# Gate sums and head means taken along in another stage, weights quantised in halves, rows passed from SBUF

### Which function is being tuned?

```python
# layer 0, attention: v = ctx @ Wv.T + bv for each sequence, and softmax(q k / 16) @ v
# layer 0, feed-forward: weights in blocks of 32, s = max|w| / 7, w = clip(round(w / s), -8, 7) * s
# layer 1, memory: q = layernorm(x); k = v = ctx
if_in = jnp.concatenate([q, k, v], axis=-1)
ig = jnp.einsum('bsf,hf->bsh', if_in, igate_w) + igate_b      # 4 heads
fg = jnp.einsum('bsf,hf->bsh', if_in, fgate_w) + fgate_b
cs = jnp.cumsum(log_sigmoid(fg), axis=2)
log_D = where(ltr, cs - swapaxes(cs_shift), -inf) + swapaxes(ig)
D = exp(log_D - max(log_D))
C = (qh @ kh.T / 8) * D
h = C / (max(abs(sum(C)), exp(-max_log_D)) + EPS) @ vh
h_norm = (h - mean(h)) / sqrt(var(h) + LN_EPS)                # mean over the 64 of a head
```

### What was edited?

- Attention of layer 0: the value weights get 12 further columns, 8 gate weights for the context and 4 that give minus the head mean; each value product runs over 268 columns, ScalarE copies the 12 sums of each token into a tile `sums` that stays in SBUF. Two value chunks use two PSUM banks. Max and reciprocal go to SBUF, not PSUM.
- Weight quantisation runs in two halves of 128x768 each, spread over more sequences, and placed ahead of VectorE's wait for the high half of the turned probabilities.
- Down product: context loads, head means, centring and the store of values are gone; the loads are in another order.
- Gate stage: only x is multiplied, with x as the stationary operand and 8 gate columns moving, 12 products a sequence; sums stay in PSUM and are added to `sums`, and four transposes turn them into rows. One of two normalisations of a sequence runs on ScalarE. The 8-bit weights are loaded earlier and turned to integers in the loop; keys, queries and values of the first three sequences are loaded in the loop.
- The rows of sequences 0 and 1 go from SBUF to SBUF; the others go through DRAM as before, and this store is waited for in the memory stage.
- Memory stage: values are loaded from a host-laid context with a column of ones; ScalarE centres them, eight activations of 128x64 a sequence.

```diff
-    EVERY, SCALED, DIVIDED, ROUNDED, MULTIPLIED, TURNED = 8, 1, 4, 4, 7, 8
+    EVERY, SCALED, DIVIDED, ROUNDED, MULTIPLIED, TURNED = 7, 2, 4, 6, 9, 11
+    PIECES = 2
...
+                def values(n, c):
+                    for h in range(DH):
+                        for t, (i, j) in enumerate(TERMS):
+                            mm = nc.tensor.matmul(ps_v[:, c * 512:c * 512 + VX], ctxp[n % 2][i][:, h * S + c * P:h * S + (c + 1) * P],
+                                                  Wvx[j][:, h * VX:(h + 1) * VX], start=h + t == 0, stop=h == DH - 1 and t == 2)
+                    return mm
...
+                    if on(n - 1):
+                        act.wait_ge(v_ready, n)
+                        a.activation(k.sums[:, :].rearrange("p (c t s h) -> p c t s h", c=SC, t=3, h=NH1)[:, :, :, n - 1, :], ps_sums,
+                                     ACT.Copy).then_inc(sums_kept, 1)
...
+                def w4_divide(i, at):
+                    pool.wait_ge(s4_step, 4 * (i + 1))
+                    whole = blocks(piece(w4[i], at))
+                    pool.tensor_tensor(whole, whole, spread(piece(inv4[i], at)), ALU.mult).then_inc(w4_divided, 1)
...
+                        if due(n, SCALED, 2):
+                            w4_scales(*due(n, SCALED, 2))
+                        if due(n, ROUNDED, 3):
+                            w4_round(*due(n, ROUNDED, 3))
                         dve.wait_ge(pTh_ready, n + 1)
...
-                    for s in range(c * SEQ, (c + 1) * SEQ):
-                        sp.wait_ge(centred, 2 * (s + 1))
-                        sp.dma_start(k.valD[s], vp[s % 2][:, :]).then_inc(v_stored[s % 2], 16)
-                        if s + CRING < k.NB:
-                            sp.dma_start(ctx[s % CRING][:, :], k.ctxN[s + CRING]).then_inc(ctx_loaded[s % CRING], 16)
...
-                    for c in range(SC):
-                        pool.tensor_tensor(heads(vp[s % 2], c)[:, :, 0:DH1], ctx_heads(ctx[s % CRING], c), mean_heads(vmean[s % MEANS], c),
-                                           ALU.subtract).then_inc(centred, 1)
...
+    DIRECT = 2
...
+        if n < self.DIRECT:
+            sp.dma_start(k.AT[i][0:3 * NH1, :], k.ap[rows, :].rearrange("h (r s) -> h r s", r=3)).then_inc(self.am_loaded[i], 16)
+            for r in range(3):
+                sp.dma_start(k.MV[i][3 * NH1 + r:3 * NH1 + r + 1, :].rearrange("o (h s) -> o h s", h=NH1),
+                             k.mp[rows, r * S:(r + 1) * S]).then_inc(self.am_loaded[i], 16)
+            return
...
                     sp.dma_start(k.xpD[s], xp[i][:, :]).then_inc(stored[i], 16)
-                    sp.wait_ge(g_ready, s + 1)
-                    sp.dma_start(k.gD[s], g[i][:, :]).then_inc(stored[i], 16)
...
-                scan.load(sp)
...
+                memory.arguments(sp, 0)
                 scan.store(sp)
-                sp.wait_ge(scan.stored, 32)
-                sp.wait_ge(rows_step, ROWS)
-                memory.arguments(sp, 0)
...
+                def project(s):
+                    pe.wait_ge(xl_ready, s + 1)
+                    for c in range(SC):
+                        out = of_gates(ps_g[s // CUT])[:, c, :, s, :]
+                        for h in range(DH):
+                            for t, (i, j) in enumerate(TERMS):
+                                mm = nc.tensor.matmul(out, part(xp[s % RING], i)[:, h * S + c * P:h * S + (c + 1) * P],
+                                                      Wp[j][:, h * N8:(h + 1) * N8].rearrange("p (t n) -> p t n", t=2),
+                                                      start=h + t == 0, stop=h == DH - 1 and t == 2, skip_group_check=True)
                     mm.then_inc(projected, 1)
...
+                for s in range(k.NB):
+                    if s + 2 < k.NB:
+                        turn(s + 2)
+                    project(s)
+                pe.wait_ge(sums_ready, 2)
+                for t, name in ((1, "f"), (0, "i")):
+                    for c in range(SC):
+                        at = (3 * c + t) * P
+                        mm = nc.tensor.transpose(scan.gate[name][:, c * P:(c + 1) * P], k.sums[:, at:at + P], k.ident[:, :])
+                    mm.then_inc(scan.sums_turned, 1)
...
+                for s in range(k.NB):
+                    high(s)
+                    if s + 2 < k.NB:
+                        normalise(s + 2)
+                    if s in INTEGERS:
+                        ints.integers(act, *INTEGERS[s])
                 scan.warm_table(act)
-                ints.integers(act, 0)
                 scan.scalar(act)
-                ints.integers(act, 1)
...
+                def centre(n):
+                    act.wait_ge(v_loaded[n % RING1], 16 * (n // RING1 + 1))
+                    for c in range(SC):
+                        for h in range(NH1):
+                            head = cols(va[n % RING1], (c * NH1 + h) * VW, DH1)
+                            s_.activation(head, head, ACT.Identity, bias=cols(k.sums, ((c * 3 + 2) * NB + n) * NH1 + h, 1)).then_inc(centred, 1)
+
                 decay(0, 0)
                 for n in range(NB + 1):
                     if on(n):
                         decay(n, 1)
                         decay(n, 2)
+                        centre(n)
```

More of the change, by code:

```diff
@@ L213, in turning, with due, piece @@
             return (i, at // 2) if 0 <= i < 3 and at % 2 == 0 else None
-        def due(n, first):
+        def due(n, first, count=1):
             i, at = divmod(n - first, EVERY)
-            return i if 0 <= i < 3 and at == 0 else None
+            return (i, at) if 0 <= i < 3 and at < count else None
+        def piece(t, at):
+            size = t.shape[1] // PIECES
+            return t[:, at * size:(at + 1) * size]
         def sources(i, g):
@@ L223, in sources @@
             return [(at % across) * down * P + at // across * P for at in range(g * GROUP, (g + 1) * GROUP)]
-        Wkp, less, Wvp = [parts() for _ in range(3)]
+        Wkp, less, _ = [parts() for _ in range(3)]
         less = less[0][:, 0:P]
+        VX = D + EXTRA
         Bq, Bk, gbv = ph.sb("bq", [P, DH]), ph.sb("bk", [P, DH]), ph.sb("gate_bv", [P, D])
@@ L372, in _ @@
                         wait(pe, v_ready, n)
-                        rows(ps_v, ctxp[n % 2], Wvp, range(1))
+                        wait(pe, sums_kept, n)
+                        values(n, 0)
                     if on(n + 1):
@@ L376, in _ @@
                     if on(n):
-                        rows(ps_v, ctxp[n % 2], Wvp, range(1, SC)).then_inc(v_done, 1)
+                        values(n, 1).then_inc(v_done, 1)
                     if on(n + 2):
@@ L510, in _ @@
                 pool.memset(zero[:, :], 0.0).then_inc(zeroed, 1)
+                for t in Wvx:
+                    pool.memset(by_half(t)[:, :, D + N8:VX], 0.0).then_inc(mean_w_ready, 1)
+                pool.wait_ge(mean_w_ready, 2)
+                for head in range(NH1):
+                    h, top = divmod(head, 2)
+                    pool.memset(by_half(Wvx[0])[top * DH1:(top + 1) * DH1, h, D + N8 + head:D + N8 + head + 1], -1.0 / DH1).then_inc(mean_w_ready, 1)
+                pool.wait_ge(mean_w_ready, 2 + NH1)
                 pool.wait_ge(zeroed, 1 + len(fixed))
@@ L1718, in __init__ @@
         R = self.R
-        self.gi, self.gf, self.li, self.lf, self.f, self.e, self.cs, self.a, self.m, self.ra, self.rm, self.ones = (
-            ph.sb(f"scan_{n}", [R, S]) for n in ("gi", "gf", "li", "lf", "f", "e", "cs", "a", "m", "ra", "rm", "ones"))
-        self.ap, self.mp = (ph.sb(f"scan_{n}", [R, 3 * S], BF16) for n in ("a_parts", "m_parts"))
+        self.gate = {}
+        self.f, self.e, self.cs, self.a, self.m, self.ra, self.rm, self.ones = (
+            ph.sb(f"scan_{n}", [R, S]) for n in ("f", "e", "cs", "a", "m", "ra", "rm", "ones"))
+        self.ap, self.mp = k.ap, k.mp
         self.Bi, self.Bf, self.warm = (ph.sb(f"scan_{n}", [R, 1]) for n in ("bi", "bf", "warm"))
@@ L1725, in __init__ @@
                                           "m_rest"))
+        ph.sems.remove(self.stored)
+        k.rows_stored = self.stored
+        self.sums_turned = ph.sem("scan_sums_turned")
     def third(self, t, i):
@@ L1734, in load_biases @@
         sp.dma_start(self.Bi[:, :], self.bi).then_inc(self.i_loaded, 16)
-    def load(self, sp):
-        for at, dst, sem in ((1, self.gf, self.f_loaded), (3, self.lf, self.f_loaded), (0, self.gi, self.i_loaded), (2, self.li, self.i_loaded)):
-            sp.dma_start(dst[:, :], self.k.gD[:, at * NH1:(at + 1) * NH1, :]).then_inc(sem, 16)
     def store(self, sp):
@@ L1936, in phase_gate_projections @@
+    CUT = 24
+    MAXIMA = {10 + 2 * i + at: (i, at) for i in range(2) for at in range(2)}
+    INTEGERS = {15 + 4 * i + at: (i, at) for i in range(2) for at in range(4 - 2 * i)}
+    with Phase(k, "gates") as ph:
+        W = ph.sb("w", [P, DH * N8])
+        Wp = [ph.sb(f"w_{part}", [P, DH * N8], F16) for part in ("high", "low")]
```

(90 more changed lines are left out.)

271 lines of the change are left out of this document (131 added, 140 removed).

### What did one profiled run look like?

How to read it: one execution, slowest core, us unless ns; L and a number is a source line. 1 busy time by engine, 2 the same in 40 slices (tenths; PEclk the granted TensorE clock), 3 DMA queues, 4 the chain that set the end, 5 groups by cost and what they waited for, 6 DMA issues and landing times. The chain is left out here.

```text
span 1667.1 us, 26717 instructions; the slowest of 8 cores (1655.5 to 1667.1 us)
## 1 busy us (share of the span) xinstructions
PE 1422.5 (85%) x9608; PEld 941.4 (56%) x9608; DVE 1262.2 (76%) x2289; ACT 934.3 (56%) x1483; POOL 502.3 (30%) x634
## 2 busy tenths in 40 slices
PE   7888797999999699959987489996977899775698
PEld 5677675455444244448874268784434687444455
DVE  4888887799799979967767558886997866575643
ACT  4666674777578768886824533444853342365321
POOL 4766762000000000015543047775463001004000
PEclk9999998999999899979999789997998898998799
DMA  6532121333355456688958869992600000000000
GB/s 192 159 109 70 58 77 47 144 152 127 126 173 185 161 176 191 188 276 277 296 185 274 233 147 184 196 204 63 213 1 26 14 15 2 0 1 26 1 1 26
DMA packets 105987, 208.15 MB, mean 125 GB/s; under 512 B 13184, under 2 KB 50944, under 8 KB 104832
## 3 DMA queue, kind: packets, MB, share of 16 engines
q1 hardware_dynamic: 105856, 206.44, 42.6%
HBM read 132.94 MB, written 73.40 MB: 124 GB/s over the span
## 5 line engine op out<-in xcount | busy, mean ns | idle before, releaser
L1104 PE MATMUL q4b_ps_u<-X,wuT_high 128*128 128x512 f16 x384 | 115.6, 383 | 4.6 <-PEq L72 2.4
L1104 PE MATMUL q4c_ps_u<-X,wuT_high 128*128 128x512 f16 x384 | 114.2, 379 | 1.0 <-PEq L72 1.0
L1104 PE MATMUL q4a_ps_g<-X,wgT_high 128*128 128x512 f16 x384 | 114.7, 380 | 0.0
L2237 ACT ACTIVATE mlstm_E<-mlstm_ps_a 128x512 f32<-128x512 f32 x96 | 57.2, 596 | 35.2 <-PE mlstm_ps_a L2172 19.8
L319 PE MATMUL att_ps_o<-uq 128*128 128x256 f16 x384 | 52.1, 290 | 28.3 <-issue 28.3
L1104 PE MATMUL q4b_ps_u<-X,wuT_low 128*128 128x512 f16 x192 | 73.4, 383 | 0.0
L1104 PE MATMUL q4a_ps_g<-X,wgT_low 128*128 128x512 f16 x192 | 72.9, 379 | 0.0
L1104 PE MATMUL q4c_ps_u<-X,wuT_low 128*128 128x512 f16 x192 | 72.8, 379 | 0.0
L1696 PE MATMUL q4d_ps_d<-wdT_high,q4d_o 128*128 128x256 f16 x384 | 66.6, 279 | 6.5 <-DVE q4d_o L1631 6.5
L1596 POOL TENSOR_TENSOR q4d_vp<-q4d_ctx,q4d_vmean 128x256 f32<-128x256 f32 x64 | 48.7, 785 | 64.7 <-DMA values<-q4d_vp 38.5
L1104 PEld LDWEIGHTS q4b_ps_u<-X,wuT_high 128*128 128x128 f16 x384 | 36.1, 98 | 55.9 <-DVE umax L1359 11.9
(11 more groups left out here) (717 smaller groups left out, 4552.7 us busy)
## 6 DMA issues: line engine op xcount, KB each, us to landing
memory_keys<-ctx_parts SPq DMA_DIRECT2D x64, 256.0 KB, 5.4
units<-q4a_gate SPq DMA_DIRECT2D x24, 512.0 KB, 2.7
q4b_gate<-units SPq DMA_DIRECT2D x24, 512.0 KB, 4.2
units<-q4b_gate SPq DMA_DIRECT2D x24, 512.0 KB, 4.9
q4c_prod<-units SPq DMA_DIRECT2D x24, 512.0 KB, 4.3
units<-q4c_prod SPq DMA_DIRECT2D x24, 512.0 KB, 5.2
q4d_o<-units SPq DMA_DIRECT2D x24, 512.0 KB, 6.7
values<-q4d_vp SPq DMA_DIRECT2D x32, 260.0 KB, 4.3
```

Source lines behind the costliest of these rows:

```text
L1104: mm = nc.tensor.matmul(out[:, b * TB:(b + 1) * TB], weights[:, h * H0 + j * P:h * H0 + (j + 1) * P], xp[:, (part * DH + h) * TB:(part * D ...
L2237: s_.activation(E[at % ERING][:, :], ps_a[at % 2][:, :], ACT.Exp).then_inc(e_ready, 1)
```

### How fast was the old version?

| what | value |
|---|---|
| time, median of 3 (lowest to highest) | 1670.45 us (1669.52 to 1798.42) |
| profiled execution, its own time | 1668.8 us |
| span of its slowest core | 1667.1 us (cores 1655.5 to 1667.1) |
| TensorE / VectorE / ScalarE / GpSimd busy | 85% / 76% / 56% / 30% |
| gate stage's loop, 864 to 938 us: TensorE, VectorE, ScalarE busy | 56.12, 49.77, 29.96 us of 74 |
| the same stretch: DMA engines' share, rate | 0.82, 256 GB/s |
| its end, 938 to 972 us: TensorE busy, granted clock | 10.71 us of 34, 0.56 |
| memory stage, 972 to 1145 us: TensorE, VectorE, ScalarE busy | 163.60, 139.63, 72.77 us of 173 |
| ScalarE idle ahead of the squares of the memory stage | 78.6 us in 32 |

### What was expected?

The prediction took TensorE to bound the down product, and TensorE and VectorE, both near 87% busy, to be fullest in attention. Terms: -5 -22 -11 +3 = -35 us, giving 1635 us; range 1618 to 1655 us.

### What happened to the run time?

The edit saved 2.4% of the run time.

The changed kernel takes 1631.78 us (median of 4 runs, 1624.08 to 1639.82) against 1672.06 us for the kernel before on the same chip: a ratio of 0.9755, 95% interval 0.9725 to 0.9786. That is 40 us less by the medians and 41 us by the ratio. The forecast was 1635 us.

A forecast was written before the change was run, and what follows sets the result against it.

The forecast's parts named there:

- Attention: Attention stage: half pieces spread the weight work that stalls VectorE, worth 8 us; columns and longer start cost 3; net 5 less.
- Down product: Down product: TensorE is busy 118.84 of 120 us, so value work taken from GpSimd, VectorE and queues is worth about nothing.
- Gate loop: Gate loop: half the bytes go; from 2.25 to 1.55 us a sequence, 72 to 50 us, 22 us less.
- Handover: Loop's end to first decay product: rows sent from SBUF and sums turned in place cut 26 to about 15 us, 11 less.
- Memory stage: Memory stage: eight centring activations, about 2.0 us a sequence, go into a ScalarE gap of 2.46 us; tight, 3 us more.
- The way to the other side: Gate loop at 0.5 clock stays at 72 us or grows, centring delays decay exponentials; about 1690 us; chance of slower 0.05.

### Why the total was right and three of its terms were not

The main cause of the measured outcome, a ratio of 0.9755 or 41 us, is waits taken out ahead of TensorE: work and transfers that could be elsewhere, or in smaller pieces, stood in front of what it needed. Four stages gave 8.7 to 13.1 us each and no single one carries the whole: VectorE's long weight pieces in attention (12.5 us), its wait for a context load in the down product (8.7 us), the traffic and order of the gate loop (11.3 us), and the queue and the sums' trip in the handover to the memory stage (10.4 us). The first two are shown by runs and traces. In the gate loop and the handover runs separate a part, and the rest is argued.

- **Attention, forecast 5 us less, measured 13.1 us less (242.9 to 229.8 us).** The mechanism was right, the term was mis-sized. Quantising three weights in whole 128x1536 pieces held VectorE up, TensorE was busy for only 4.2 to 5.2 us in at least five stretches of 8 us, and its clock fell to 0.60 to 0.87 in four of them. I took 8 us for the stalls, an estimate with no row behind it, and set 3 us against them for the added columns and a longer start. The 8 us match the idle time alone, which fell by 8.1 us on core 3. What I left out is the clock: TensorE's busy time fell by 5.0 us more, with the granted clock at 0.96 before and 1.00 after. Putting whole pieces back in the changed kernel brought the stage back to 242.3 us, so the stalls are worth 12.5 us and the added columns and copies do not show.
- **Down product, forecast nothing, measured 8.7 us less (137.7 to 129.0 us).** This step failed. "TensorE is busy 118.84 of 120 us" was read from 744 us on and left out the first 19 us, where it was busy 12.1. There VectorE waited 8.45 us in its list for a context load, ahead of the low halves (the second fp16 part of what TensorE multiplies) of the second tile, and TensorE had the one long gap of the stage, 6.8 to 9.8 us on all eight cores against 1.1 to 1.6 us after the change. With only the head means moved a tile later, in the kernel before, the stage fell to 133.4 us, and on three cores to 129.0 to 129.4 us; the other five had new gaps of up to 2.6 us, and the kernel got no faster (1672.29 us), as the same work came out at the stage's end. The Trainium skill, "Perfetto Trace Analysis", section "Tensor Engine Instruction (MATMUL, LD_WEIGHTS)", calls VectorE's execution queue strictly first in, first out. The trace agrees, with 8.45 us. GpSimd's centring slowed some low halves too: 0.68 us each without it and up to 1.10 us beside it, 2.71 us for the three behind the wait against 1.89 us for three without it. On core 3 that is 0.8 us of the gap; elsewhere in the stage the slow ones left TensorE no gap. The Trainium skill, "GPSIMD Engine Reference", section "1. Specifications", says that GpSimd shares its SBUF interfaces with VectorE and that instructions with two SBUF inputs contend; the low half is such an instruction, and the trace agrees.
- **Gate loop, forecast 22 us less, measured 11.3 us less (68.5 to 57.2 us).** The 10.7 us between them have two parts. The forecast took the loop for 72 us before, and from its first to its last transpose it was 68.5 us: 3.5 us. The rest, 7.2 us, is the end point, 57.2 us for a forecast 50. That estimate fits a loop that carries only its own work: with the first loads of the memory stage put back behind the loop it took 49.8 us. The step that failed is leaving the moved-in loads (3.1 MB, on queues that the stores need) out of the sum; with them ScalarE waited 12.2 us for stores and without them 6.3 us, and they cost 7.4 us of the loop. Nor were bytes the main part of what the loop could lose: leaving the reads of the context parts out of the kernel before gave 5.5 us (63.0 us). A ring of three and one normalisation on ScalarE are among what may have given the rest, not separated.
- **Handover, from the gate loop's last transpose to the first decay product, forecast 11 us less, measured 10.4 us less, by another cause.** I put the 12 us behind the scan down to a trip of the rows through DRAM. With all rows sent through DRAM in the changed kernel the handover stayed at 17.6 us, and the store took 2.0 us, not 8.7. The 8.7 us were a place in the queue, behind 15 loads. With these loads behind the loop again the handover rose by 3.9 us, to 21.5 us, though the rows of the first two sequences went from SBUF to SBUF. That leaves 6.5 us that no run took apart: by the traces of core 3, 4.6 us are the sums turned in place, between the last transpose and the gate input. From the last row part to the first decay product passed 12.4 us before, 11.1 us with the loads behind the loop and the rows from SBUF, and 6.8 us in the changed kernel. So the short way may be worth up to 1.3 us in a full queue; in the changed kernel, whose queue is empty then, it was worth nothing measurable.
- **Memory stage, forecast 3 us more, measured 1.1 us more, inside its spread (173.3 to 181.9 us over the cores).** The 3 us added for a tight fit were not needed: centring was free, and without it the stage took 173.6 us. It used 59 of the 75.3 us that ScalarE waited ahead of the squares.
- **The way to the other side, a slow clock in the gate loop, came true in a part of its condition and not in its price.** The granted clock fell from 0.90 to 0.58 there, and four transposes took 1.09 us instead of 0.66. The loop still got shorter: twelve short products started within 0.34 us. The other part, centring that delays the exponentials, did not come.

The two terms forecast too small (by 8.1 and 8.7 us) and the one forecast too large (by 10.7 us) cancelled for the most part. That is luck, and the total is no ground for trusting the steps. And the early loads pay badly: they saved 3.9 us in the handover and cost 7.4 us in the loop, a net loss of 3.5 us by the medians of the stages; the kernels' times, 1626.09 us without them in the loop and 1631.78 us with them, point the same way with intervals that overlap.

### What carries over to other kernels?

Before calling work off the path, read the start and the end of its stage by themselves. VectorE took its list in order here, with 8.45 us lost to it, so a wait for a load that nobody needs yet holds up what stands behind it, and work moved later may come out at the stage's end. A slow small transfer may be slow only for what was issued ahead of it on the same queues; look at the issues before it before giving it a shorter way, and price the place that they would move to: here they cost more in the loop (7.4 us) than they held up behind it (3.9 us). Long pieces of side work on an engine near 90% busy are worth cutting and putting at its own waits. Here the gaps on TensorE were paid again in its clock, 8.1 us idle and 5.0 us busy.

### What did the runs show of the hardware that I had not expected?

- Products with a 128x128 stationary operand and 8 moving columns, each with its own weight load, started about 31 ns apart (twelve from 895.96 to 896.30 us) in a stretch where the transposes ran at half clock; each record says 0.17 to 0.21 us for the product and 0.10 to 0.15 us for the load.
- The same store of 128 rows was waited for 2.0 us with empty queues and 8.7 us behind 3.1 MB of loads; for SBUF-to-SBUF transfers behind such loads TensorE was idle 5.33 us.
- Beside GpSimd's elementwise subtractions VectorE's 128x1024 low halves took either 0.68 us, as alone, or about 1.10 us. Three in a row took 2.71 us beside them and 1.89 us without.
